# Attention scores from two float32r parts in four row strips, and a new order of TensorE's step

### Which function is being tuned?

```python
def proj_h(w):                       # 16 heads of dh = 8
    hh = w.reshape(B, T, h, dh)
    sp = jnp.clip(hh[..., 1:], -5.0, 5.0)
    x0 = jnp.sqrt(1.0 + jnp.sum(sp ** 2, axis=-1, keepdims=True) + EPS)
    return jnp.transpose(jnp.concatenate([x0, sp], axis=-1), (0, 2, 1, 3))
q = proj_h(v @ Wq.T)
k = proj_h(v @ Wk.T)
sc = (-jnp.einsum('bhqi,bhki->bhqk', q[..., :1], k[..., :1])
      + jnp.einsum('bhqc,bhkc->bhqk', q[..., 1:], k[..., 1:])) / dh ** 0.5
at = jax.nn.softmax(sc, axis=-1)
out = jnp.einsum('bhqk,bhkc->bhqc', at, vv)
...
x = x + attention(xn) + experts(xn)  # expert width 352, silu(gate) * up, then down
```

### What does the change do?

q and k are split into two float32r parts instead of three bf16 parts, and the four products of a head are stacked in 32 rows. The four heads of a group take one row strip of 32 rows each, in stacks of [128, S] instead of [128, 4, S]. The transposes take q and k themselves instead of the parts, and the split is made while the shared bank is read. The vector and scalar passes that made the bf16 parts are gone, as are the zero rows of the stacks. TensorE's order in a step was: both score pairs, weighting, gate and up, shared bank; it is now: pair 1, gate and up, shared bank, pair 2, weighting. The steps at which parts are transposed, and at which the stacks of the next iteration are loaded (`late`), are others.

```diff
-NPART = 3
-SROWS = NPART * NPART * DH
-KROWS = P
+NPART = 2
+KH = NPART * NPART * DH
...
-    Stage(1, 2, qkv=((1, (2, 3, 4, 5, 6), (12, 14, 15)), (2, (11, 13, 15, 16, 18), (24, 25, 26))), late=27),
-    Stage(2, 6, qkv=((2, (2, 4, 6, 10, 13), (19, 21, 24)),), wo=((-2, 28, 30),), ffn=FK, late=26),
+    Stage(1, 2, qkv=((1, (2, 3, 4, 5, 6), (11, 12)), (2, (10, 13, 14, 15, 16), (21, 22))), late=23),
+    Stage(2, 6, qkv=((2, (2, 3, 4, 6, 9), (15, 17)),), wo=((-2, 28, 30),), ffn=FK, late=18),
...
-SPLIT_ACT = {1: "squares", 3: "roots", 5: "first", 7: "second"}
-SPLIT_DVE = {2: ("sums",), 4: ("time",), 6: ("rest",), 8: ("last",)}
+SPLIT_ACT = {1: "squares", 3: "roots"}
+SPLIT_DVE = {2: ("sums",), 4: ("time",)}
...
-        qst = [sb(f"qst{k}", [KROWS, HG, S], BF16) for k in range(2)]
-        kst = [sb(f"kst{k}", [KROWS, HG, S], BF16) for k in range(2)]
+        qst = [sb(f"qst{k}", [P, S], F32R) for k in range(2)]
+        kst = [sb(f"kst{k}", [P, S], F32R) for k in range(2)]
...
-                sp.dma_start(kst[par][0:SROWS].rearrange("r h s -> r (h s)"),
-                             k_rows[1, bass.ds(g, 1)].to_broadcast((NPART, NPART * DH, HG * S))
-                             ).then_inc(stack_loaded[par], 16)
-                for r in range(NPART):
-                    rows = slice(NPART * DH * r, NPART * DH * (r + 1))
-                    sp.dma_start(qst[par][rows].rearrange("r h s -> r (h s)"),
-                                 q_rows[0, g, r:r + 1].to_broadcast((NPART, DH, HG * S))
+                for i in range(HG * NPART):
+                    rows = slice(NPART * DH * i, NPART * DH * (i + 1))
+                    sp.dma_start(kst[par][rows].bitcast(F32), k_rows[1, g, i:i + 1].to_broadcast((NPART, DH, S))
+                                 ).then_inc(stack_loaded[par], 16)
+                for h in range(HG):
+                    rows = slice(KH * h, KH * (h + 1))
+                    sp.dma_start(qst[par][rows].bitcast(F32), q_rows[0, g, h:h + 1].to_broadcast((NPART, NPART * DH, S))
                                  ).then_inc(stack_loaded[par], 16)
...
-            def part_copy(src, t, partT=partT):
-                V.tensor_copy(partT[:, t].rearrange("p w s -> p (w s)"), src).then_inc(s["lent_read"], 1)
+            def read_part(src, hb, w, partT=partT):
+
+                V.tensor_copy(partT[:, 0, w], src).then_inc(s["part_hi"], 1)
+                dve.wait_ge(s["part_hi"], affine(hb, 2, w + 1))
+                V.tensor_tensor(partT[:, 1, w], src, partT[:, 0, w].bitcast(F32), ALU.subtract
+                                ).then_inc(s["lent_read"], 1)
...
-                    for hp in range(2):
-                        if st or sg.carry:
-                            pe.wait_ge(s["exp_done"], affine(it, 2 * STEPS, 2 * st + hp - 1))
-                        for h in (2 * hp, 2 * hp + 1):
-                            last = M(ps[:, h, :], kst[par][:, h, kb * P:(kb + 1) * P],
-                                     qst[par][:, h, qh * QH:(qh + 1) * QH], start=True, stop=True)
-                        last.then_inc(s["scores_ready"], 1)
+                    if st or sg.carry:
+                        pe.wait_ge(s["exp_done"], affine(it, 2 * STEPS, 2 * st + hp - 1))
+                    for h in (2 * hp, 2 * hp + 1):
+                        rows = slice(KH * h, KH * (h + 1))
+                        last = M(ps[:, h, :], kst[par][rows, kb * P:(kb + 1) * P],
+                                 qst[par][rows, qh * QH:(qh + 1) * QH], start=True, stop=True)
+                    last.then_inc(s["scores_ready"], 1)
...
                 for st in range(STEPS):
-                    scores(st)
-                    if st:
-                        weigh(it, st - 1)
-                    elif sg.carry:
-                        weigh(it - 1, STEPS - 1)
+                    scores(st, 0)
                     if st in sg.gu:
                         gate_up(sg.gu[st])
                     for use in sg.at[st]:
                         lent_bank(use)
...
+                    scores(st, 1)
+                    if st:
+                        weigh(it, st - 1)
+                    elif sg.carry:
+                        weigh(it - 1, STEPS - 1)
```

More of the change, by code:

```diff
@@ L101, in __init__ @@
         self.y_at, self.gu = Y_AT[:ffn], {st: n for st, n in GU_AT.items() if n < 3 * ffn}
-        uses = [(8 * n + 9, "o", n) for n in range(3)]
+        uses = [(8 * n + 10, "o", n) for n in range(3)]
         if self.carry:
-            uses += [(1, "o", 3)]
+            uses += [(2, "o", 3)]
         uses += [(st + 1, "logits", 1 + i) for i, st in enumerate(logits)]
@@ L128 @@
     Stage(0, 1, logits=(6, 10, 12), late=20),
-    Stage(1, 2, qkv=((1, (2, 3, 4, 5, 6), (12, 14, 15)), (2, (11, 13, 15, 16, 18), (24, 25, 26))), late=27),
-    Stage(2, 6, qkv=((2, (2, 4, 6, 10, 13), (19, 21, 24)),), wo=((-2, 28, 30),), ffn=FK, late=26),
+    Stage(1, 2, qkv=((1, (2, 3, 4, 5, 6), (11, 12)), (2, (10, 13, 14, 15, 16), (21, 22))), late=23),
+    Stage(2, 6, qkv=((2, (2, 3, 4, 6, 9), (15, 17)),), wo=((-2, 28, 30),), ffn=FK, late=18),
     Stage(6, 7, wo=((-2, 28, 30),), ffn=FK_LAST, late=24),
-    Stage(7, 8, wo=((-2, 2, 4), (-1, 26, 27))),
+    Stage(7, 8, wo=((-2, 2, 4), (-1, 27, 28))),
 ]
-SPLIT_ACT = {1: "squares", 3: "roots", 5: "first", 7: "second"}
-SPLIT_DVE = {2: ("sums",), 4: ("time",), 6: ("rest",), 8: ("last",)}
-SPLIT_ALONE = {1: ("squares", "sums"), 2: ("roots",), 4: ("time", "first"), 5: ("rest",), 6: ("second",), 7: ("last",)}
+SPLIT_ACT = {1: "squares", 3: "roots"}
+SPLIT_DVE = {2: ("sums",), 4: ("time",)}
+SPLIT_ALONE = {1: ("squares", "sums"), 2: ("roots",), 4: ("time",)}
 HEAD_HB = 2
 HEAD_USES = ([u for hb in range(HEAD_HB) for u in [("vT", hb, 0)] + [("qkv", hb, j) for j in range(HJ)]]
-             + [("part", hb, t) for hb in range(HEAD_HB) for t in range(NPART)])
+             + [("part", hb, w) for hb in range(HEAD_HB) for w in range(2)])
 RANK_AT = 17
@@ L159, in block_program @@
     out_d = out.rearrange("b (p j) d -> b p j d", j=JT)
-    qk_d = nc.dram_tensor("qk_parts", (2, B, GB, NPART, DH * HG, S), BF16, kind="Internal").ap()
+    qk_d = nc.dram_tensor("qk_parts", (2, B, H, NPART, DH, S), F32, kind="Internal").ap()
     v_d = nc.dram_tensor("v_aug", (B, GB, P, JT, HG * VA), F32, kind="Internal").ap()
@@ L193, in block_program @@
         ident = sb("ident", [P, P])
-        identb = sb("identb", [P, P], BF16)
         wqkv_s = sb("wqkv_s", [P, 3 * D])
@@ L204, in block_program @@
         rest = sb("rest", [P, HJ, 2 * D])
-        qss = sb("qss", [P, 2 * HJ * GB, HG])
-        parts = sb("parts", [P, NPART, HJ, 2 * D], BF16)
-        partT = sb("partT", [P, NPART, 2, HJ * P], BF16)
+        qss = sb("qss", [P, 2 * HJ * H])
+        partT = sb("partT", [P, NPART, 2, HJ * P], F32R)
         vbuf = sb("vbuf", [P, GB, HJ, HG * VA])
-        qst = [sb(f"qst{k}", [KROWS, HG, S], BF16) for k in range(2)]
-        kst = [sb(f"kst{k}", [KROWS, HG, S], BF16) for k in range(2)]
+        qst = [sb(f"qst{k}", [P, S], F32R) for k in range(2)]
+        kst = [sb(f"kst{k}", [P, S], F32R) for k in range(2)]
         vst = [sb(f"vst{k}", [P, JT, HG * VA]) for k in range(2)]
@@ L228, in block_program @@
         qk_1, rest_1 = (w_ex[i][:, 0:HJ * 2 * D].rearrange("p (j n) -> p j n", j=HJ) for i in range(2))
-        partT_1 = ex[:].rearrange("p a h q -> p (a h q)").bitcast(BF16)[:, 0:NPART * 2 * HJ * P].rearrange(
+        partT_1 = ex[:].rearrange("p a h q -> p (a h q)").bitcast(F32R)[:, 0:NPART * 2 * HJ * P].rearrange(
             "p (t w s) -> p t w s", t=NPART, w=2)
@@ L249, in block_program @@
         O_BANK, GU_BANK, LENT = 4, 5, 7
-        names = """consts x_loaded w_loaded zeros_set zero_filled vbuf_ones stacks_zero
+        names = """consts x_loaded w_loaded zeros_set zero_filled vbuf_ones
             stats_ready mv_ready sd_ready rstd_ready xn_ready clipped vsq_ready ss_ready
@@ L257, in block_program @@
             rows_ready lent_written lent_read qksq_ready qkss_ready q0_ready comp0
-            p0_ready rest_ready p1_ready p2_ready part_stored v_stored
+            part_hi part_stored v_stored
             scores_ready exp_done pv_done o_free o_rec
@@ L267, in block_program @@
         NZERO = -(-FT * ST * D // P // 1024)
-        NSTACK = 1 + NPART + 1
+        NSTACK = HG * NPART + HG + 1
         def affine(i, a, c):
@@ L314, in store_v, with store_part @@
                              vbuf[:].rearrange("p g j n -> p g (j n)")).then_inc(s["v_stored"], 16)
[L316 to L320, removed]
+            def store_part(b, half, w, src=partT):
+                dst = qk_d.rearrange("w b h t c (a s) -> w b t a h c s", a=2)
+                for t in range(NPART):
+                    sp.dma_start(dst[w, b, t, half], src[:, t, w, :].bitcast(F32)).then_inc(s["part_stored"], 16)
             def load_stack(g, par):
-                k_rows = qk_d.rearrange("w b g t n s -> w (b g) (t n) s").rearrange("w g (tc h) s -> w g tc (h s)", h=HG)
```

(79 more changed lines are left out.)

2 lines of the change are left out of this document (removed).

### What did one profiled run look like?

The page is one execution under the profiler, slowest core; times in us unless marked ns, Lnnn a source line. Parts: engine busy times, 40 slices in busy tenths (PEclk is TensorE's granted clock), DMA queues, the critical chain, the costliest instruction groups (busy, mean ns, idle before and its releaser), DMA issues.

```text
span 903.9 us, 14421 instructions
## 1 busy us (share of the span) xinstructions
PE 765.8 (85%) x4932; PEld 328.4 (36%) x4932; DVE 494.1 (55%) x1315; ACT 584.6 (65%) x684; POOL 150.5 (17%) x152
## 2 busy tenths in 40 slices
PE   1623998999749999799998999899998989999961
PEld 0310331222124445354453455444444444431211
DVE  7683266176215664456654565455663776527537
ACT  1312778877626786468765687566975767789850
POOL 7000006776000000000000000000000000057770
PEclk9955999999969999899998999989999989999985
DMA  3024302223412223221232223322234220132320
GB/s 105 26 74 184 158 29 75 93 90 105 155 63 78 80 97 115 100 97 55 96 120 104 81 86 99 119 80 73 86 107 131 96 70 11 51 94 77 97 76 23
DMA packets 39366, 80.31 MB, mean 89 GB/s; under 512 B 5152, under 2 KB 27680, under 8 KB 37024
## 3 DMA queue, kind: packets, MB, share of 16 engines
q1 hardware_dynamic: 35232, 71.42, 22.9%
q0 software_dynamic: 4096, 8.40, 3.1%
HBM read 54.63 MB, written 25.17 MB: 88 GB/s over the span
## 4 chain that ended last, share of the span: by engine, by line
PE 57%; DMA 15%; DVE 11%; POOL 7%; ACT 4%; issue 4%; SPq 3%; POOLq 0%; DVEq 0%
PE ps L1211 17%; PE ps L1228 16%; DMA vst<-v_aug 10%; PE ps L1276 10%; PE ps L1243 5%; PE ps L1148 4%; POOL v_all L453 3%; POOL xn_all L453 3%; ACT ex L522 3%; PE ps L1172 3%; DMA qk_parts<-partT 3%; SPq L331 2%; DVE xn_all L612 1%; PE ps L1178 1%; DMA qk_parts<-ex 1%
## 5 line engine op out<-in xcount | busy, mean ns | idle before, releaser
L522 ACT ACTIVATE ex<-ps 128x1024 f32<-128x1024 f32 x512 | 496.5, 1022 | 207.4 <-PE ps L1228 205.9
L1228 PE MATMUL ps<-qst,kst 128*128 128x512 bf16 x1024 | 279.4, 390 | 63.8 <-DMA vst<-v_aug 60.5
L1211 PE MATMUL ps<-ex,vst 128*9 128x512 f32 x2048 | 272.8, 605 | 4.3 <-DVE osb L1012 4.0
L1228 PEld LDWEIGHTS ps<-qst,kst 128*128 128x128 bf16 x1024 | 87.3, 100 | 208.9 <-ACT ex L522 88.7
L453 POOL DMA_INDIRECT xn_all<-expert_out,slot x32 | 31.7, 989 | 586.1 <-DMA expert_out<-ys_s 576.7
L1276 PE MATMUL ps<-xs_hi,w_hi 128*128 128x256 f32 (+1 forms) x234 | 77.0, 329 | 5.8 <-DVE xs_hi L1055 3.8
L1276 PEld LDWEIGHTS ps<-xs_hi,w_hi 128*128 128x128 f32 (+1 forms) x234 | 42.0, 180 | 106.9 <-issue 82.8
L1012 DVE COPY osb<-ps 128x512 f32<-128x512 f32 x32 | 22.1, 691 | 97.3 <-PE ps L1211 97.3
L1211 PEld LDWEIGHTS ps<-ex,vst 128*9 128x9 f32 x2048 | 30.4, 88 | 116.6 <-issue 107.0
L444 POOL DMA_INDIRECT expert_in<-xn_all,slot x64 | 64.1, 1001 | 42.1 <-DVE slot L832 22.9
L518 ACT ACTIVATE th<-ps 128x256 f32<-128x256 f32 (+1 forms) x117 | 44.9, 383 | 40.1 <-PE ps L1276 40.1
(11 more groups left out here) (185 smaller groups left out, 635.0 us busy)
## 6 DMA issues: line engine op xcount, KB each, us to landing
w_ex<-wpack SPq DMA_DIRECT2D x39, 544.0 KB, 3.3
kst<-qk_parts SPq DMA_DIRECT2D x16, 576.0 KB
qst<-qk_parts SPq DMA_DIRECT2D x48, 192.0 KB
qk_parts<-partT SPq DMA_DIRECT2D x42, 128.0 KB
xs_s<-expert_in SPq DMA_DIRECT2D x39, 128.0 KB, 3.4
expert_out<-ys_s SPq DMA_DIRECT2D x39, 128.0 KB, 1.7
expert_in<-w_ex SPq DMA_DIRECT2D x9, 512.0 KB, 7.5
v_aug<-vbuf SPq DMA_DIRECT2D x8, 288.0 KB, 2.5
```

What stands on the lines that cost most here:

```text
L522: A(ex[:, st % 2, 2 * hp:2 * hp + 2, :], ps[:, 2 * hp:2 * hp + 2, :], ACT.Exp, scale=DH ** -0.5, bias=SHIFT).then_inc(s["exp_done"], 1)
L1211: last = M(bank(O_BANK)[32 * h:32 * h + VA, :], vst[par][:, kb, h * VA:(h + 1) * VA], ex[:, st % 2, h, :], start=(kb == 0), stop=(kb == JT ...
L1228: last = M(ps[:, h, :], kst[par][:, h, kb * P:(kb + 1) * P], qst[par][:, h, qh * QH:(qh + 1) * QH], start=True, stop=True)
```

### How fast was the old version?

| what | value |
|---|---|
| median of 3 runs (lowest, highest) | 908.14 us (903.22, 909.77) |
| profiled execution, its span | 903.9 us |
| PE busy | 765.8 us (85%) |
| ACT busy | 584.6 us (65%) |
| DVE busy | 494.1 us (55%) |
| POOL busy | 150.5 us (17%) |
| chain that ended last | PE 57%, DMA 15%, DVE 11%, POOL 7%, ACT 4% |
| bytes moved by DMA | 80.31 MB |

### Did it help?

The edit cost 9.9% of the run time.

The changed kernel takes 997.06 us (996.49 to 997.28), against 908.14 us before: ratio 1.099, 95% interval 1.094 to 1.103. It is 9.9% slower.

What follows compares the result with a forecast made beforehand. TensorE was taken to bound the iterations with expert work. Savings of 50 + 16 + 12 + 4 + 8 = 90 us, less 10 for smaller transfers and float32r weight loads, gave 908 - 80 = 828 us, range 796 to 872.

Steps and rivals of the forecast that it cites:

- the new order costs nothing: TensorE's step: reordering was to cost 0 us, since a pair's exponential runs behind the gate or the weighting.
- the 50 us that the strips were to bring: Scores in steps with expert work: 0.65 us a step instead of 0.96, 0.31 saved on about 160 steps, 50 us.
- A pair of strips: Scores of two heads in row strips: the array held 0.21 us plus a switch of about 0.11, 0.32 us.
- The switch of 0.11 us: Around a pair's score products on TensorE: about 0.11 us, taken as 0.96 less four times 0.213.
- One pass for float32r and strips side by side: Score products: 512 float32r columns at one per cycle, about 0.21 us, with a pair's two heads running at once.
- The strongest rival: Scores: serial strips and two float32r passes, about 1.9 us a step, about 1015 us; slower by over 1% given 0.05.
- The 16.0 us of waits for the stacks: Between expert iterations: earlier stores and loads of the stacks were to remove these waits, 16.0 us.
- The early part: The early 44.5 us of waits: most of the second wait, say 12 us, and 4 us of the head were to go.
- the 4 us given to the head: First wait of the early part: losing the vector passes that made the bf16 parts was to save an estimated 4 us.
- 12 of it were to go: Second wait of the early part: earlier stores and loads of the stacks were to take most of it, say 12 us.
- TensorE bounds the expert iterations: Five of eight iterations, with expert work: TensorE sets the pace, busy 135.6 of 140 us against ScalarE's 100.4.

### Why was the prediction wrong?

Forecast were 828 us, range 796 to 872, and 91% for faster; measured were 997.06 us, 9.9% slower than 908.14.

- **The step that failed was that the new order costs nothing**, argued from ScalarE alone: a pair's exponential runs behind the gate or the weighting. The order is the main cause of the slowdown. With the strips kept and TensorE's step put back in the old order the kernel took 864.64 us; the new order added 132 us to that. It does so in three ways. Four kernels with the weighting last in the step tell them apart: the changed kernel itself (997.06 us), the one with VectorE's copy of the weighted sums moved behind the gate's work (916.64), the one with the two score pairs put together (899.20), and the one with both moves (865.48).
- First, the order sends the two score pairs apart. Four strips run side by side, and two strips take as long as four: 0.43 us in either case. Strips also start 0.09 us later behind work on the full array. So the four heads cost 0.53 us a step together and 0.95 apart, where the bf16 products took 0.96: apart, nothing is left of the 50 us that the strips were to bring. With the copy moved and the pairs apart TensorE is busy for 105.0 us in an expert iteration, against 104.8 before the change and 93.4 with the pairs together. In the kernel's time the split is 51 us (916.64 against 865.48).
- Second, it puts the weighting last in TensorE's step and the gate early. VectorE's copy of the sums waits for that weighting and is the first of its step, so the weight split and the gate's products behind it come late. TensorE then idles for up to 2.1 us at a time, and for 12.2 us of an iteration instead of the 5.4 us with the copy moved. With the pairs together this is 34 us of the kernel (899.20 against 865.48).
- Third, the two together bring the granted clock of an expert iteration down to 0.86, while either alone leaves it at 0.97. With the levels of 2.4 and 1.2 GHz that is some 36 us of an iteration at the lower one instead of 7. This goes with the 47 us by which both exceed their sum, nearly all of it in TensorE's busy time. The clock falls behind gaps in other kernels too: with the same order on the bf16 kernel, which idles as much (11.9 us an iteration), it fell behind a gap of 2.3 us and was back within about 3 us; that kernel kept a mean of 0.97 and lost only 28 us. In the changed kernel it stayed low for about 10 us behind a gap of 1.8 us. Why it stays low so long only with gaps and lone pairs together wasn't tried further and is open.
- **A pair of strips was mis-sized**: 0.32 us was forecast, 0.43 measured, and 0.09 more a step on entry stood in no term. The switch of 0.11 us was read from full-array bf16 products; a slot of strips bears about 0.22 us beside its 0.21 us of columns. With bf16 operands in the same strips it bore 0.09 us less, and their weight load is shorter by as much (92 ns against 181). The Trainium skill, in "TensorEngine Tiling (Array Packing)", section Key Properties, says that different tiles load and multiply in parallel and that a change of the tiling mode drains the array. The traces agree on the first (four products in 0.51 us, of 0.497 us each); a fixed cost for each slot is what the second would give, though no run here separates a drain from the weight load.
- One pass for float32r and strips side by side were right. With bf16 operands in the same strips a product fell by 102 ns, not by the 213 ns of a second pass. The strongest rival, strips in series with two passes, gave 1015 us (its terms add up to about 1020), near the measured time by luck: its mechanism isn't there.
- The 16.0 us of waits for the stacks between expert iterations did vanish: 0.9 us were left. The early part didn't gain as forecast. The scores began 16.7 us earlier, four times the 4 us given to the head, but iteration 2 began at 257 us instead of 260: the wait for its stacks grew from 16.2 to 18.7 us where 12 of it were to go, and the steps between took longer, at a granted clock of 0.84 instead of 0.94. The loads of these stacks began 8.4 us earlier (at 233.8 us), but the twelve of them took 8.0 us to issue where four had taken 3.1.
- That TensorE bounds the expert iterations was right, and the iteration of the strips in the old order, 100.9 us, shows how far it holds: TensorE's busy time fell by 12.6 us against before, the iteration by 8.2. The wait for the stacks went (4.0 us), and waits for VectorE came up (7.1 us).

### What carries over to other kernels?

Price a row-strip product by its slot, not by its columns, and issue all the strips that fit in one slot together: an order that sends half of them elsewhere can give back all that strips save, as it did here. When the order of one engine's step changes, walk the other engines' orders too: an instruction that waits for the work moved last holds up all that stands behind it in its queue. Test two changes of one diff apart before judging either: here the diff without its new order gave 4.8%, and the whole diff lost 9.9%.

### What did the runs show of the hardware?

Products in four row strips of 32 rows, each 512 float32r columns and writing its own PSUM bank, ran fully side by side, four in 0.43 us; two took the same 0.43 us. With bf16 operands four took 0.34 us. Work on the full array ahead of strips held TensorE for 0.09 us longer than ahead of full-array bf16 products (twelve down products 1.43 us against 1.34). The granted clock was 1.2 GHz for some 10 us behind a TensorE gap of 1.8 us in the kernel with lone pairs, and for about 3 us behind a gap of 2.3 us in the bf16 kernel. Kernels with as much idle time in an iteration (13.9 us with the pairs together, 11.9 us with bf16) kept a mean of 0.97, so idle time alone didn't set the clock.
